# Attention sums on four 64x32 tiles, the first pair's values projected in place, and a new order at the start and at the end of a decoder layer

### Which function is being tuned?

```python
qkv = x @ w_qkv + b_qkv                                  # 16 heads of 8 features
scores = einsum('bhqd,bhkd->bhqk', q, k) / 128 ** 0.5    # kept where |q - k| <= 32
x = layernorm(x + (softmax(scores) @ v) @ w_out + b_out)
x = layernorm(x + cross_attention(x, context))           # 77 keys, same 16 heads, biases
e = argmax(softmax(x @ gate_w)); p = its probability
x = layernorm(x + p * (gelu(x @ w1[e] + b1[e]) @ w2[e] + b2[e]))
```

### Which lines change?

The value sums: each 128x64 tile becomes two tiles of 64 rows by 32 columns (two heads each), whose sums go to two banks (`AV`, `AV + 1`). The first pair's values are projected straight onto the rows where `vx` wants them, and ScalarE copies them from there; the other values still go by DMA. Cross values have a tile of their own, `v_x`. The queries of self attention are spread by pairs, not by halves; queries and keys are projected ahead of the values; the cross weights, context and second projections move into the units 0 to 5. The zeroing of `vx` is cut into four parts on GpSimd, VectorE and ScalarE. The output projection goes to the bank of the transposes back. Behind the last unit the last pair's output stands ahead of the other routing work. Filler matmuls move: one of 384 columns ahead of the sums of units 0 to 3 and of every odd unit of cross attention.

```diff
 def values(m, constants):
+    if u == 0 and m >= 2:
+        pe.wait_ge(s_av, m // 2)
+    filler(CONST, constants, S)
     pe.wait_ge(s_pt, m + 1)
+    if m == 0:
+        pe.wait_ge(s_vx_first, J)
     ...
     for k, (i, (first, step, number, query)) in enumerate(zip(c.key_blocks, c.sums)):
         for h in range(2):
-            o = bank(AV)[64 * h:64 * h + 64, u * S + query:u * S + query + number * Q]
-            last = mm(o, vx[:, b, i, :, :, 2 * u + h].rearrange("p j w -> p (j w)"), blocks_of[:, h, first:...:step, :],
-                      start=k == 0, stop=..., tile_position=(0, 64 * h), skip_group_check=True)
+            for r in range(2):
+                g = 2 * u + h
+                keys_of = slice(2 * Q * r, 2 * Q * r + 2 * Q)
+                last = mm(bank(AV + r)[Q * g:Q * g + Q, query:query + number * Q],
+                          vx[keys_of, b, i, 2 * r:2 * r + 2, :, g].rearrange("p j w -> p (j w)"),
+                          blocks_of[keys_of, h, first:...:step, :],
+                          start=k == 0, stop=..., tile_position=(2 * Q * r, Q * g), skip_group_check=True)
...
+def project_first_values(to_bank):
+    for b in range(CH):
+        for i in range(NQ):
+            at = (b * NQ + i) * HD * G
+            for j in range(J):
+                last = mm(bank(to_bank)[Q * j:Q * j + Q, at:at + HD * G], xt[:, b, Q * i:Q * i + Q], w_v[:, j],
+                          start=True, stop=True, tile_position=(0, Q * j), skip_group_check=True)
+    last.then_inc(s_vx_ps, 1)
...
 # TensorE, start
-    if half == 0:
-        project_values(self_, 0, AV)
-    project(self_.w[0], xt, half, S, 2 + 2 * half, self_.s_q_ps)
-    project(self_.w[1], xt, half, S, 3 + 2 * half, self_.s_k_ps)
-(cross weights, scores(0), scores(1), second values, biases, context, filler(OUT, 2))
+project(self_.w[0], xt, 0, S, 2, self_.s_q_ps)
+project(self_.w[1], xt, 0, S, 3, self_.s_k_ps)
+project_first_values(AV)
+project_values(self_, CH, ROWS - CH, CONST)
+scores(0)
+scores(1)
+project_values(self_, ROWS, ROWS, AV)
+project(self_.w[0], xt, 1, S, 4, self_.s_q_ps)
+project(self_.w[1], xt, 1, S, 5, self_.s_k_ps)
...
 # TensorE, units
-for m in range(2 * UNITS + 6):
+for m in range(2 * UNITS):
     ...
+    if m == 1: cross_weights()
+    if m == 2: context_features()
+    if m == 3: value biases
     ...
-    if m < 4:
-        filler(OUT, 1)
-    values(m)
+    values(m, 1 if m < 4 or m >= UNITS and m % 2 else 0)
+last_pair = PAIRS - 1
+normed_features(last_pair - 1)
+back(last_pair)
+features(last_pair)
+gate(NCH - 2)
+project_out(last_pair)
+filler(SPARE, 5)
+places(1)
+normed_features(last_pair)
+gate(NCH - 1)
+filler(SPARE, 3)
 places(2)
...
 # ScalarE, start
+nc.scalar.activation(zero_of(slice(B - CH, B))..., ones..., ACT.Copy, scale=0.0)
+copy(w_v..., w_qkv[:, 2 * D:]...)
 for half in range(2):
     copy(xt[:, halves(half), :]..., bank(half))
-values(self_, 0, AV)
 queries(0, 2)
-queries(1, 4)
+first_values(AV)
+values(self_, 0, CONST)
...
 # VectorE, start and units
-v.memset(vx_flat[:, 4096:8192], 0.0)
+v.memset(zero_of(slice(ROWS, ROWS + CH)), 0.0)
 keys(self_, 0, 3)
 queries(0)
 maxima(0)
-keys(self_, 1, 5)
+queries(1)
 maxima(1)
     ...
+    if m == 0:
+        keys(self_, 1, 5)
     if m == 1:
-        queries(1)
+        queries(2)
+    if m == 5:
+        queries(3)
```

More of the change, by code:

```diff
@@ L177, in build @@
         self_.kn, cross.kn = kn, kn_x
+        self_.v_sb, cross.v_sb = v_sb, v_x
         self_.kv_t, cross.kv_t = xt, context_t
@@ L185, in build @@
         s_vx_last = sem("s_vx_last")
+        s_vx_ones = sem("s_vx_ones")
+        s_vx_ps = sem("s_vx_ps")
+        s_vx_first = sem("s_vx_first")
+        s_qk_bias = sem("s_qk_bias")
+        s_vx_late = sem("s_vx_late")
+        s_w_v = sem("s_w_v")
         s_bias_ps = sem("s_bias_ps")
@@ L315, in spread_head @@
         def spread_head(c, queue, half, j, s):
+            seqs = slice(CH, ROWS) if c.masked and half == 0 else halves(half)
             for i, n in c.loads_v:
-                queue.dma_start(vx[Q * j:Q * j + n, halves(half), i, j, :, :],
-                                v_sb[Q * i:Q * i + n, halves(half), j, :, :]).then_inc(s, 16)
+                queue.dma_start(vx[Q * j:Q * j + n, seqs, i, j, :, :],
+                                c.v_sb[Q * i:Q * i + n, seqs, j, :, :]).then_inc(s, 16)
         halves = lambda half: slice(ROWS * half, ROWS * half + ROWS)
@@ L467, in queries_pair @@
                 last.then_inc(cross.s_qx_pool, 1)
[L469 to L473, removed]
-            queries(1)
-            pool.wait_ge(s_pt, 2)
-            residual()
+            queries(2)
+            queries(3)
+            pool.wait_ge(s_pt, 4)
+            for k in range(NCH):
+                residual(k)
             def sort_tiles(i):
@@ L519, in project, with project_values @@
                 mm(bank(to_bank)[:, 0:ROWS * n], w, x_t[:, halves(half), 0:n], start=True, stop=True).then_inc(s, 1)
[L521 to L524, removed]
+            self_rows = w_v[:].rearrange("p j m -> p (j m)")
+            def project_values(c, first, number, to_bank):
+                by_rows = self_rows if c.masked else c.w[2]
+                for i in range(number):
+                    last = mm(bank(to_bank)[0:c.n_keys, i * D:(i + 1) * D], c.kv_t[:, first + i, 0:c.n_keys], by_rows,
                               start=True, stop=True)
                 last.then_inc(c.s_v_ps, 1)
+            def project_first_values(to_bank):
+                for b in range(CH):
+                    for i in range(NQ):
+                        at = (b * NQ + i) * HD * G
+                        for j in range(J):
+                            last = mm(bank(to_bank)[Q * j:Q * j + Q, at:at + HD * G], xt[:, b, Q * i:Q * i + Q], w_v[:, j],
+                                      start=True, stop=True, tile_position=(0, Q * j), skip_group_check=True)
+                last.then_inc(s_vx_ps, 1)
             def value_bias(c):
-                mm(bank(OUT)[:, c.at * D:c.at * D + D], bias_cols[:, 4 + c.at:5 + c.at].broadcast_to([P, P]), c.w[3],
+                mm(bank(BACK + c.at)[:, 3 * D:4 * D], bias_cols[:, 4 + c.at:5 + c.at].broadcast_to([P, P]), c.w[3],
                    start=True, stop=True).then_inc(s_bias_ps, 1)
@@ L558, in scores, with filler, values @@
                 last.then_inc(s_scores, 1)
-            def values(m):
+            def filler(b, n, at=0):
+                for _ in range(n):
+                    mm(bank(b)[:, at:], ones_bf[:], wide[:, at:], start=True, stop=True)
+            def values(m, constants):
                 c, n = chains[m // UNITS], m % UNITS
                 b, u = divmod(n, 2)
+                if u == 0 and m >= 2:
+                    pe.wait_ge(s_av, m // 2)
+                filler(CONST, constants, S)
                 pe.wait_ge(s_pt, m + 1)
-                if n == 0:
+                if m == 0:
+                    pe.wait_ge(s_vx_first, J)
+                if n == (2 * CH if c.masked else 0):
                     pe.wait_ge(c.s_vx[0], 16 * (J - 1 if c.masked else J) * len(c.loads_v))
-                if m == 0:
+                if m == 2 * CH:
                     pe.wait_ge(s_vx_last, 16 * len(c.loads_v))
@@ L575, in values @@
                     for h in range(2):
[L576 to L578 removed]
+                        for r in range(2):
[3 more added lines that the diff above has]
+                                      vx[keys_of, b, i, 2 * r:2 * r + 2, :, g].rearrange("p j w -> p (j w)"),
+                                      blocks_of[keys_of, h, first:first + step * (number - 1) + 1:step, :],
+                                      start=k == 0, stop=k == len(c.sums) - 1, tile_position=(2 * Q * r, Q * g), skip_group_check=True)
                 last.then_inc(s_av_ps, 1)
[L581 to L583 removed]
             def back(n):
                 if n == 0:
[L587 removed]
+                    pe.wait_ge(cross.s_out_bias, 1)
+                else:
+                    pe.wait_ge(s_normed, n)
                 for i in range(CH):
                     pe.wait_ge(s_av, CH * n + i + 1)
[L590 to L592 removed]
+                    heads = bank(BACK)[:, i * 2 * S:(i + 1) * 2 * S].rearrange("p (g r q) -> p r g q", g=G, r=2)
+                    for r in range(2):
+                        last = tr(heads[:, r], av_all[:, CH * (n % NCH) + i, r, :], ident[:])
                 last.then_inc(s_back, 1)
@@ L602, in project_out @@
                 c, k = chains[n // NCH], n % NCH
[L603 to L606, removed]
+                pe.wait_ge(c.s_x_bo, k + 1)
                 pe.wait_ge(s_att_t, n + 1)
+                mm(bank(BACK)[:, OUT_AT:OUT_AT + CH * D], ident[:], x_bo[:, of_pair(k), :].rearrange("p b d -> p (b d)"), start=True, stop=False)
                 for i in range(CH):
-                    last = mm(bank(OUT)[:, i * D:(i + 1) * D], att_t[:, CH * k + i, :], c.w[3], start=False, stop=i == CH - 1)
```

(161 more changed lines are left out.)

90 lines of the change are left out of this document (50 added, 40 removed).

### Where does the old version spend its time?

The page is one execution under the profiler, slowest core; times in us unless marked ns, Lnnn a source line. Parts: engine busy times, 40 slices in busy tenths (PEclk is TensorE's granted clock), DMA queues, the critical chain, the costliest instruction groups (busy, mean ns, idle before and its releaser), DMA issues.

```text
span 159.7 us, 5506 instructions
## 1 busy us (share of the span) xinstructions
PE 139.1 (87%) x2071; PEld 116.2 (73%) x2071; DVE 120.0 (75%) x343; ACT 98.5 (62%) x386; POOL 66.0 (41%) x116
## 2 busy tenths in 40 slices
PE   7997999999999999989899994796759999999600
PEld 7956786989989888877789774462228999999500
DVE  4996689577968969899898986545824888999620
ACT  3243977769868888898998884111306776776200
POOL 8999050001106116061230101276310288888880
PEclk9999999999999999999999999779599999999975
DMA  5853222294111620117966000493013232000100
GB/s 121 182 94 80 48 53 54 42 250 135 26 40 33 178 84 19 28 42 291 385 263 252 12 2 0 112 357 143 18 52 77 57 86 51 28 21 22 30 0 0
DMA packets 20435, 15.04 MB, mean 94 GB/s; under 512 B 9055, under 2 KB 17768, under 8 KB 20411
## 3 DMA queue, kind: packets, MB, share of 16 engines
q1 hardware_dynamic: 19403, 13.32, 28.7%
q0 software_dynamic: 864, 1.19, 2.5%
q10 hardware_dynamic: 144, 0.20, 0.7%
HBM read 7.24 MB, written 6.24 MB: 84 GB/s over the span
## 4 chain that ended last, share of the span: by engine, by line
PE 49%; POOL 16%; DVE 14%; ACT 8%; issue 7%; DMA 3%; SPq 0%; POOLq 0%; DVEq 0%
PE ps L577 16%; POOL out L501 9%; PE ps L555 8%; POOL rstd L506 6%; DVE pt L956 5%; ACT prob_x L824 4%; PE ps L524 4%; PE ps L643 3%; DVE qx L929 2%; PE ps L550 2%; PE ps L592 2%; PE ps L609 2%; PE ps L598 2%; DMA slots<-x_rows,slot_of 1%; PE ps L620 1%
## 5 line engine op out<-in xcount | busy, mean ns | idle before, releaser
L577 PE MATMUL ps<-pt,vx 128*64 128x128 f32 (+2 forms) x448 | 34.7, 294 | 3.2 <-DVE pt L956 2.9
L577 PEld LDWEIGHTS ps<-pt,vx 128*64 128x64 f32 x448 | 29.4, 211 | 9.0 <-DVE pt L956 5.2
L824 ACT ACTIVATE prob<-ps,mx 128x64 f32<-128x64 f32 (+1 forms) x128 | 29.6, 374 | 3.1 <-DVE mx L945 3.1
L453 POOL TENSOR_TENSOR rstd<-var_eps,neg_half 128x2 f32<-128x2 f32 x8 | 5.7, 707 | 58.2 <-DVE var_eps L979 58.2
L824 ACT ACTIVATE prob_x<-ps,mx 128x77 f32<-128x77 f32 x128 | 29.3, 392 | 0.0
L787 ACT ACTIVATE av_all<-ps 128x256 f32<-128x256 f32 (+1 forms) x31 | 10.3, 333 | 25.2 <-PE ps L577 14.2
L901 ACT ACTIVATE pt<-ps,b_cur 128x128 f32<-128x128 f32 x60 | 17.1, 370 | 3.9 <-PE ps L751 3.9
L501 POOL DMA_INDIRECT out<-qx x15 | 16.1, 1070 | 3.0 <-issue 3.0
L751 PE MATMUL ps<-av_all,w_cur 128*128 128x128 f32 x120 | 16.4, 280 | 0.0
L956 DVE STREAM_TRANSPOSE pt<-prob_x 128x768 f32<-128x768 f32 x16 | 15.6, 973 | 0.4 <-ACT prob_x L824 0.2
L764 PE MATMUL ps<-w_all,pt 128*128 x120 | 15.7, 275 | 0.0
(11 more groups left out here) (158 smaller groups left out, 244.0 us busy)
## 6 DMA issues: line engine op xcount, KB each, us to landing
slots<-pad SPq DMA_DIRECT2D x8, 520.0 KB, 4.7
w_all<-in_L_ffn_w SPq DMA_DIRECT2D x4, 512.0 KB, 3.8
vx<-in_L_ffn_w SPq DMA_DIRECT2D x1, 2048.0 KB, 10.2
vx<-v_sb SPq DMA_DIRECT2D x44, 32.0 KB, 1.9
qx<-slots SPq DMA_DIRECT2D x15, 65.0 KB, 1.8
x<-in_x SPq DMA_DIRECT2D x2, 256.0 KB, 4.1
b_all<-in_L_ffn_b SPq DMA_DIRECT2D x1, 512.0 KB, 4.8
slots<-pad SPq DMA_DIRECT2D x1, 455.0 KB, 3.7
```

What stands on the lines that cost most here:

```text
L577: last = mm(o, vx[:, b, i, :, :, 2 * u + h].rearrange("p j w -> p (j w)"), blocks_of[:, h, first:first + step * (number - 1) + 1:step, :], ...
L824: last = nc.scalar.activation(o, bank(pair(m) + i)[:, at:at + size], ACT.Exp, bias=mx[:, m % 2, i, a:a + 1])
```

### What were the times without the change?

| what | value |
|---|---|
| median of 3 runs | 163.79 us (161.64 to 165.39) |
| profiled execution, own time | 161.75 us |
| its span | 159.7 us |
| busy TensorE | 139.1 us (87%) |
| busy VectorE | 120.0 us (75%) |
| busy ScalarE | 98.5 us (62%) |
| busy GpSimd | 66.0 us (41%) |
| mean granted TensorE clock | 0.959 |
| chain that ended last | PE 49%, POOL 16%, DVE 14%, ACT 8% |
| value sums (L577), TensorE | 448 records, 34.7 us |

### What was predicted before the run?

TensorE was taken to bound the self units, with VectorE next; 163.8 us less 5.5 (start), 3 (value tiles) and 1 (last pair's output) gave 154.3 us, range 148 to 161.

### Faster or slower?

The kernel now needs 2.2% more time.

The changed kernel takes 166.65 us in the median of 4 executions (165.23 to 170.23), the kernel before 162.71 us beside it; the ratio is 1.0215 with a 95% interval of 1.0109 to 1.0321. It is slower, by 1 to 3%. (Ratios leave out executions that were disturbed; medians hold all.) Beside the later runs the kernel before took 164.7, 166.0 and 164.8 us in the median, so 162.71 us is the lowest of its medians and the loss may be smaller than 2%. The profiled execution of the changed kernel is the longest of its four: its span is 168.2 us, those of the other three are 163.5 to 165.2 us. The mean granted TensorE clock of the four is 0.895, 0.934, 0.912 and 0.920. The profiled execution of the kernel before (161.75 us, 0.959) is near its fastest: in later executions it took 164.1 to 170.4 us at 0.951 down to 0.892. So the two profiles lie further apart than the two medians.

What follows compares the result with a forecast made beforehand.

Steps and rivals of the forecast that it cites:

- the first term of the sum: Start of the attention units: reordering queries, keys, values and setup work gains 5 to 6 us, entered as 5.5 us.
- The hole at the start: Between first and second unit's values, 8.1 us apart: about 5.5 us is order, not work, and can be closed.
- An earlier first score: At the start: the first score comes earlier, an estimated 2 us, counted within the 5 to 6 us gained.
- The moved work: Cross weights, context and second projections moved into units 0 to 5: hands back perhaps 2 us of the start's gain.
- The tiles: Attention units' value sums: four overlapping tiles speed them until VectorE limits; half of that taken, about 3 us.
- The eight added fillers: Attention units: the added clock fillers fall on an engine that has room once the value sums are faster.
- The last pair's output first: After the last unit: the last pair's output ahead of the other routing gains an estimated 1 us.
- The way to slower: Value sums: each smaller record keeps 69 to 77 ns, costing 32 us more, about 190 us; slower at all 0.08.

### Why was the prediction wrong?

The step that failed is the first term of the sum, 5 to 6 us gained at the start: it counted on closing a hole between the first two units that wasn't there, and priced the work moved into the units 0 to 5 (a unit is one of the 32 steps of attention) at 2 us. The runs showed the first sums 2.1 us earlier, but 27.1 us instead of 17.8 from unit 0 to unit 6. Neither waits that the new order could bring nor the granted clock were terms of the sum.

The main cause of the slower time: the change moved the transposes of the context into unit 2 of the attention and put them behind the scores of unit 4. There TensorE waits for ScalarE and ScalarE for TensorE, and unit 2 comes 2.2 us late. With those transposes alone moved ahead of the scores, everything else of the change kept, the kernel took 160.1 us beside 164.8 us for the kernel before: a change that was 2.15% slower becomes 2.8% faster. In the profiled execution of the changed kernel TensorE's granted clock falls to half (1.2 of 2.4 GHz) at about 24 us, right behind these waits, for 10 us, and at 44 us for nearly 14 us more; with the transposes moved, the traced execution stayed at full clock there. That the waits bring the falls is argued from this, not shown: with fillers (matmuls whose results nobody reads) put into the first wait, the clock still fell in the one execution that was traced, at 26 us.

Where the profiled spans differ, 168.2 us against 156.3 with the transposes moved, the 11.9 us are 1.5 us before the first unit's sums (where the two kernels do the same; over the kernels with this start these sums begin at 16.2 to 18.1 us), 2.2 us between units 1 and 2 (about 0.5 us of it records at half clock), 2.9 us in units 2 to 4 (11.0 for 8.1 us), most of them at half clock, and 5.3 us in units 6 to 10 (14.5 for 9.2 us, from the sums of unit 6 to those of unit 10) at half clock; the rest cancels. So about 8 us of the profiled loss lie in stretches at half clock, and a little under 2 us are plain waiting. The other executions of the changed kernel are 3 to 5 us shorter at higher mean clocks, and none was traced, so their split stays open. That the clock carries its own price is seen within kernels: four equal executions with the transposes moved took 157.9 and 158.0 us at mean clocks of 0.95 and 162.2 and 162.8 us at 0.92 to 0.93. That the clock is not all is seen across them: at 0.92 to 0.93 the kernel with the move, 162.2 and 162.8 us, is still 2.4 to 3.0 us faster than the changed one at 0.934, 165.2 us. And at like mean clocks the changed kernel and the kernel before lie within 2 us of each other (165.2 us at 0.934 beside 164.5 at 0.933; 167.1 at 0.920 beside 165.4 at 0.922; 170.2 at 0.895 beside 170.4 at 0.893): without the move, what the change gains and what it costs nearly cancel, and a good part of the measured loss goes with the lower clock.

Point by point:

- **The hole at the start, 5 to 6 us to gain: wrong, and read wrongly.** The prediction took 19.84 and 27.98 us in the chain for the sums of the first and the second unit. The chain shows only work that lies on it. The timeline of the kernel before has two more units between them:

```profile
19.77 1.17 PE L577 MATMUL ps<-pt,vx 128*64 128x96 f32 x16
22.02 1.17 PE L577 MATMUL ps<-pt,vx 128*64 128x96 f32 x16
25.56 1.18 PE L577 MATMUL ps<-pt,vx 128*64 128x96 f32 x16
27.98 1.18 PE L577 MATMUL ps<-pt,vx 128*64 128x96 f32 x16
```

  The 8.2 us are three units, 2.7 us each, hardly more than the steady 2.45 us: 0.9 us in all where the prediction counted 5.5. TensorE was busy for 17.51 of 17.70 us from unit 0 to unit 6, so the work moved into the units 0 to 5 came on top.
- **An earlier first score, an estimate of 2 us: about right.** The first scores begin at 12.5 us instead of 13.6 and the sums of unit 0 at 17.7 instead of 19.8; in the kernel with the transposes moved, which has the same start, at 11.0 and 16.2.
- **The moved work gives back 2 us: too small.** Without the wait and at full clock, the way from unit 0 to unit 6 takes 21.8 us instead of 17.8, so 4 us; with the wait and the low clock 27.1 us, so 9.4.
- **The tiles, 3 us, called half of what VectorE allows: the mechanism and the size were right in this order, the working wasn't.** The prediction's bounds, 0.4 us for each of 16 self units and 0.2 us for each of 16 cross units, add up to 9.6 us, whose half is 4.8. A self unit's sums fell from 1.10 to 0.73 us, where the overlap of the scores would have given 0.56. With the transposes moved and the clock full all the way, units 6 to 15 took 20.2 us instead of 22.7 before and units 15 to 31 took 37.7 instead of 39.2: 4 us. With the old tiles in the new order, at full clock too, they took 22.5 and 38.4 us, so about 3 of the 4 us are the tiles. TensorE stayed the busier engine in the first of these stretches, 19.25 of 20.20 us beside 18.55 for VectorE. In the changed kernel itself the half clock turned that stretch into a loss of 2.8 us. The Trainium skill says in "TensorEngine Tiling (Array Packing)", Key Properties, that different tiles load weights and multiply in parallel; the trace agrees, with 23 ns for a record on four tiles where it was 69 ns on two.
- **The granted clock was no term of the sum.** The rows showed 1.00 in both stretches and the prediction counted the freed TensorE time as free. The Trainium skill says in "TensorE: Matmul & The Clock Gate", Part 1: The HAM clock gate, that this gate has two states only, full and half; the trace agrees, as its low stretches read 0.50.
- **The eight added fillers fall on an engine with room: true of the cross units, where they stand** (TensorE was busy for 35.70 of 37.80 us there). The clock fell in the self units. Two fillers in every self unit from the third on and 26 more in units 2 to 6, with the context transposes moved, went with a clock of 1.00 through all units, at 162.4 us, but took back most of what the tiles give: from the sums of unit 11 to those of unit 15 it was 10.0 us, without fillers at full clock 9.1, before 10.4.
- **The last pair's output first, 1 us: given back.** The last layer norm ends 8.8 us behind the start of the last sums instead of 10.1. But twelve fillers ahead of the expert blocks, which ran at full clock before, ran mostly at half clock after (0.66 from 124.9 to 128.9 us). Before, then after, these fillers and the first transpose of a block:

```profile
117.57 2.76 PE L583 MATMUL ps<-wide,ones_bf 128*128 128x512 bf16 x12 [2.40 <-issue]
120.17 0.70 PE L744 MATMUL ps<-ident,qx 128*128 128x128 f32 x2
```

```profile
124.93 4.13 PE L600 MATMUL ps<-wide,ones_bf 128*128 128x512 bf16 x12 [2.38 <-issue]
128.85 0.64 PE L804 MATMUL ps<-ident,qx 128*128 128x128 f32 x2
```

  4.13 - 2.76 = 1.4 us, and from the last sums to the blocks it is 20.7 us, as before.
- **The way to slower, each record keeping its 69 ns: not what happened.** A record took 23 ns; the slower side came through the order.

What stays open: the split between waiting and clock in the executions that were not traced; whether the waits make the clock fall, and why it fell more in some executions of one kernel than in others; and how much of the loss of the new tiles in the old order (171.8 us beside 164.7) is the tiles and how much the shared banks.

### What carries over to other kernels?

The chain of waits skips what isn't on it: before a gap in it is called a hole, the timeline of the engine has to show that nothing of the kind ran there. When setup work is moved into a pipeline of several engines, look at each moved piece for a pair of engines that now wait for each other within one step; here the place of a few transposes, before or behind one unit's scores, was worth about 5% (a ratio of 0.972 to the kernel before instead of 1.0215). And time freed on TensorE isn't yet time gained: compare the granted clock of every stretch, and several executions, before a change is judged.

### What did the runs show of the hardware?

- On two tiles of 128 rows by 64 columns 16 records of 80 columns on average took 1.10 us, 69 ns each. On four tiles of 64 by 32 twice the records took 0.73 us.
- From 44 to 57 us of the changed kernel the granted clock was 0.51 while TensorE's records left no gap (busy 13.00 of 13.00 us); a busy share of 100% in the profile says nothing of the clock.
- One and the same kernel (the changed one with two gaps filled) ran at mean clocks from 0.893 to 0.948, and its time followed, 168.88 to 161.22 us. The kernel before ran from 0.892 to 0.959, at about 170 us down to 161.75.
